# Recording the look-up steps of an alignment on GpSimd in two operations instead of on VectorE in one

### Which function is being tuned?

```python
D = sqrt(max(|a_j|^2 + |b_i|^2 - 2 a.b, 0))
R[j, i] = D[j, i] + min(R[j-1, i], R[j, i-1], R[j-1, i-1])
# walk back from the last cell: diagonal, up or left, whichever R is smallest
# expanded[j] = sum of the context rows i that the path pairs with token j
x = x + expanded
```

### Which lines change?

GpSimd records the steps of all chunks but the last two. It has no form here of the one VectorE instruction, so it subtracts first and adds the constant to the result in a second instruction, which waits for the first. As `Nk` is one tile and the reader is now on another engine, `runs` of VectorE waits on the semaphore `b_step` until the record before has been written. `record` of VectorE stays for the last two chunks, after the loop. What SyncE waits for is the same semaphore as before.

```diff
@@ block.gpsimd, after the constants
                     pool.memset(Hpath[:, T:T + 1], (S - 1) * STEP).then_inc(s_const, 1)
 
+                    def record(c):
+
+                        pool.wait_ge(b_run, c + 1)
+                        dst = dn_view[:, c * (2 * CHUNK * BI):c * (2 * CHUNK * BI) + CHUNK * BI]
+                        dst = dst.rearrange("p (c i) -> p c i", i=BI)
+                        ch.link(pool.tensor_tensor(dst, Nk[:, :, 0:BI], Nk[:, :, 1:BI + 1], ALU.subtract))
+                        pool.tensor_scalar(dst, dst, STEP, None, ALU.add).then_inc(b_step, 1)
+
+                    for c in range(CHUNKS - 2):
+                        record(c)
+
@@ block.vector, runs(c)
                         if c:
                             v.wait_ge(b_carry, 2 * c)
+                            v.wait_ge(b_step, c)
                         v.tensor_tensor_scan(Nk[:, :, :].rearrange("p c i -> p (c i)"),
@@ block.vector, the loop over rows
                         if r == 1 and k >= 2:
                             runs(k - 2)
-                        if r == 2 and k >= 2:
-                            record(k - 2)
```

### Where does the old version spend its time?

One profiled execution on the slowest core, in us unless ns is written; L12 is line 12 of the kernel. 1 busy time (PEld: TensorE's weight loads), 2 busy tenths in 40 slices (PEclk: granted clock), 3 DMA queues, 4 the chain that ended last, 5 costly groups with the idle time before them and its releaser, 6 DMA issues.

```text
span 817.6 us, 16161 instructions
## 1 busy us (share of the span) xinstructions
PE 739.2 (90%) x5740; PEld 580.0 (71%) x5740; DVE 647.0 (79%) x1348; ACT 439.1 (54%) x879; POOL 442.5 (54%) x379
## 2 busy tenths in 40 slices
PE   6975798887899989999989999898799999999997
PEld 4753454355578767888777887686688877888987
DVE  6856997988877999987999988989989794544342
ACT  4864786754545433655446556535456344554442
POOL 6000000011667776897878986767788786443343
PEclk9997999998899999999999999999999999999999
DMA  8759464953141111111111111101213201000000
GB/s 263 215 153 330 120 177 132 328 170 122 39 130 31 35 41 52 40 41 40 39 35 46 40 40 26 40 27 40 78 40 92 82 26 50 1 26 1 27 27 26
DMA packets 65722, 66.79 MB, mean 82 GB/s; under 512 B 13078, under 2 KB 54363, under 8 KB 65388
## 3 DMA queue, kind: packets, MB, share of 16 engines
q1 hardware_dynamic: 64972, 60.37, 25.0%
q10 hardware_dynamic: 672, 5.41, 1.9%
HBM read 51.41 MB, written 13.11 MB: 79 GB/s over the span
## 4 chain that ended last, share of the span: by engine, by line
PE 41%; DVE 21%; issue 9%; POOL 6%; ACT 2%; POOLq 0%; DVEq 0%; ACTq 0%
PE bank L1336 8%; PE bank L1128 6%; PE bank L1129 6%; PE bank L1130 6%; DVE d_acc L1946 4%; PE bank L1324 3%; PE bank L1270 2%; DVE d_xc L1963 2%; PE bank L1282 2%; DVE d_y L1983 2%; PE bank L1397 2%; DVE d_zs L1956 2%; PE bank L1399 1%; PE bank L1398 1%; POOL d_accq L1749 1%
## 5 line engine op out<-in xcount | busy, mean ns | idle before, releaser
L1946 DVE SCALAR_TENSOR_TENSOR d_acc<-bank,cw,d_acc 128x504 f32<-128x504 f32 (+2 forms) x192 | 140.7, 733 | 36.4 <-ACT d_acc L1547 31.1
L1718 POOL TENSOR_TENSOR d_steps<-d_da_s,tri 128x1024 fp32r<-128x1024 f32 x64 | 124.6, 1947 | 25.0 <-DVE d_da_s L1908 25.0
L1739 POOL TENSOR_TENSOR d_yg<-d_y,d_zs 128x512 f32<-128x512 f32 x64 | 84.1, 1314 | 83.9 <-DVE d_y L1983 83.9
L1336 PE MATMUL bank<-w_out,d_yg 128*128 128x256 f32 x512 | 128.0, 393 | 0.2
L1730 POOL TENSOR_TENSOR d_M<-d_decay,d_G 128x512 f32<-128x512 f32 x64 | 88.4, 1381 | 28.4 <-ACT d_decay L1560 14.9
L1336 PEld LDWEIGHTS bank<-w_out,d_yg 128*128 128x128 f32 x512 | 92.3, 190 | 14.7 <-POOL d_yg L1739 0.5
L1759 POOL TENSOR_TENSOR d_steps<-d_th,d_steps 128x256 fp32r<-128x256 f32 x72 | 52.9, 758 | 72.1 <-ACT d_steps L1642 70.2
L1547 ACT ACTIVATE d_acc<-bank,cb,cw 128x512 f32<-128x512 f32 x64 | 49.7, 776 | 71.7 <-PE bank L1130 71.6
L1705 POOL MEMSET d_gate<- 128x4 f32 x1 | 0.1, 109 | 157.1 <-POOLq L341 157.1
L1567 ACT ACTIVATE d_th<-d_acc 128x512 f32<-128x512 f32 x64 | 40.4, 631 | 81.4 <-DVE d_acc L1946 81.3
L2087 DVE TENSOR_TENSOR d_th<-d_th,bank 128x512 f32<-128x512 f32 x32 | 21.9, 686 | 73.7 <-PE bank L1384 62.2
(11 more groups left out here) (315 smaller groups left out, 1876.0 us busy)
## 6 DMA issues: line engine op xcount, KB each, us to landing
cr<-in_ctx_dram SPq DMA_DIRECT2D x32, 512.0 KB, 5.0
d_w_tile<-w_low SPq DMA_DIRECT2D x64, 256.0 KB, 2.6
w_raw<-in_L_attn_W_in_dram ACTq DMA_DIRECT2D x2, 2128.0 KB, 16.7
w_low<-a_ct SPq DMA_DIRECT2D x16, 256.0 KB, 4.4
w_in<-e_pair SPq DMA_DIRECT2D x16, 256.0 KB, 4.2
e_pair<-a_ct SPq DMA_DIRECT2D x9, 256.0 KB, 2.9
X<-in_x_dram SPq DMA_DIRECT2D x4, 512.0 KB, 7.8
distances<-a_ds SPq DMA_DIRECT2D x16, 128.0 KB, 3.4
```

Of the source, the lines that this page charges most:

```text
L1336: mm = pe.matmul((p_o0, p_o1)[t // 2][:, half(t)], lhsT=yg[:, i % 2, P * t:P * t + P], rhs=w_out[:, c, :], start=(c == 0 and t % 2 == 0), ...
L1718: pool.tensor_tensor(steps[:, i % 2], da_s[:, g % 2, :, 2 * c:2 * c + 2].rearrange("p q (h o) -> p q h o", o=1).broadcast_to([P, 2 * GT, 2 ...
L1739: pool.tensor_tensor(yg[:, i % 2], y1[:, i % 2], zs[:, i % RING], ALU.mult).then_inc(sm["yg_done"], 1)
L1946: ins = v.scalar_tensor_tensor(a, p_x[:, :].rearrange(AL, t=T)[:, :, 0:T - back], cw[:, i % CT, k:k + 1], a, ALU.mult, ALU.add)
```

### How long did it take before?

| what | value |
|---|---|
| median of 3 runs | 816.22 us (815.87 to 819.82) |
| the profiled execution's own time | 819.29 us |
| its span | 817.6 us |
| busy, share of the span: PE, DVE, ACT, POOL | 90%, 79%, 54%, 54% |
| one chunk, from a `near` (L613) at 86.37 us to the next at 89.78 us | 3.41 us |
| from the `near` at 89.78 us to the `runs` scan (L621) at 90.62 us | 0.84 us |
| one `runs` scan (L621), 128x260 fp16 | 678 ns |
| one `record` (L630), 128x256 fp16, the one at 88.31 us | 0.40 us |
| POOL idle between its last set-up instruction and 174.90 us | 157.1 us |
| a POOL TENSOR_TENSOR of 128x256 fp32 (L1759, in a later phase) | 758 ns |
| a POOL TENSOR_SCALAR of 32x256 fp32 (L391, set-up) | 0.85 us |
| VectorE's wait for the table (DMA) before the first look-up at 140.88 us | 3.29 us |

### What happened to the run time?

The kernel now needs 0.55% more time.

The kernel became slower: 822.76 us against 816.77 us (medians of 6 runs each), a ratio of 1.0055 with a 95% interval of 1.0034 to 1.0076. The profiled span went from 817.6 to 822.2 us.

The account below looks back on a forecast made before the run. Between 70 and 135 us VectorE's own order was taken as the bound; removing 17 records would save 3.2 us at most, limited by the TensorE and ScalarE loop to 17 x 0.11 = 1.9 us; forecast 814.3 us, range 812.3 to 816.6.

Parts of the forecast that it names:

- GpSimd is empty there: In the recurrence between 70 and 135 us, GpSimd was taken to have no other work beside its two new operations.
- about 1.8 us against 2.6 us of room: GpSimd's two operations per chunk: about 0.76 + 0.85 us, some 1.8 with waits; 2.6 us before the next scan needs the tile.
- the loop through TensorE and ScalarE: From near tile to look-up scan to the near tile two chunks on: 3.30 us a chunk, limiting the gain to 1.9 us.
- the 3.2 us of the records themselves: In VectorE's order, 17 records leave, each costing 0.19 us rather than its row's 0.40: 3.2 us at most.
- a delay of the stage carries through: After the recurrence, the table, 63 look-ups and warm-up matmuls, starting on the 52nd look-up, were to move along; no separate size.
- The strongest way to a slower kernel: At the look-up scan: GpSimd needs 1.5 us per operation, a chunk takes 3.75 us, 5.8 us more, 822 us; slower 0.07.

### Why was the prediction wrong?

The prediction was 814.3 us, a small gain. The kernel became slower, 822.76 us against 816.77 us, as VectorE is held while GpSimd reads SBUF, the on-chip memory in which both find these tiles.

**The main cause.** Each row of the alignment's recurrence is a minimum of two pieces of R, its table of path costs, and a scan over two tiles, so every VectorE instruction there has two SBUF inputs. GpSimd's subtract, which starts while VectorE goes from one row to the next, stretched a scan from 0.35 to 0.69 us, and its add of the constant stretched the next minimum from 0.22 to 0.38 us. That is 0.50 us lost, for a record (the step that the change moved) that had cost VectorE 0.19 us. A chunk went from 3.41 to 3.72 us, which over 16 chunks is 4.9 us of the 6.0 us that the kernel lost. With the two GpSimd instructions replaced by memsets, which only write, the scan took 0.35 us again and the kernel 814.75 us, against 818.79 us for the kernel before beside it. With the records back on VectorE and the same two GpSimd instructions on private tiles that nobody waits for, the scan took 0.76 us and the kernel 829.27 us against the same 818.79. So it is neither the shared tile nor the new wait, but GpSimd's reading beside two-input instructions of VectorE. With GpSimd running one subtract of twice the width on such private tiles, the scan took 1.18 us and ended 0.15 us after the subtract: it is held until GpSimd is through, not slowed evenly.

**The step that failed.** The prediction said that GpSimd is empty there, and costed its two instructions by their own length alone, about 1.8 us against 2.6 us of room. The length was about right (0.61 + 0.85 us, 1.55 us with the gap, done 1.4 us before the next look-up scan), but what they do to their neighbour was left out: a term put at nothing without a reason, which measured 0.50 us a chunk. The trace before could have told it. In the mixer, one line of VectorE with two SBUF inputs appears at 195.35 us, where GpSimd is idle, and at 260.08 us, where it is not; VectorE's timeline of the kernel before:

```profile
195.35 0.29 DVE L1877 SCALAR_TENSOR_TENSOR d_dtn<-d_dtv 128x128 f32<-128x128 f32 x1
...
260.08 1.23 DVE L1877 SCALAR_TENSOR_TENSOR d_dtn<-d_dtv 128x128 f32<-128x128 f32 x1
```

And GpSimd's timeline of the kernel before, at the second place:

```profile
259.88 1.27 POOL L1749 TENSOR_TENSOR d_accq<-d_accq,d_ysq 128x512 f32<-128x512 f32 x1
```

The same 128x128 instruction takes 0.29 us and 1.23 us, and the long one ends 0.16 us after GpSimd's (261.15 us). "SBUF — State Buffer" of the Trainium skill, section "Who interferes with whom", states it as a rule: "A DVE instruction with two SBUF inputs contends with a GpSimd instruction that reads SBUF, not with one that only writes it" (DVE is VectorE). The traces agree on both halves: 0.69 us beside the subtract, 0.35 us beside the memset.

That it matters whether both inputs lie in SBUF shows in the mixer of the kernel before. Two lines of VectorE have the same operation and shape there, but `d_zs` reads one of its inputs from a bank of PSUM, where TensorE puts its results, and `d_xc` reads both from SBUF (64 executions each, shortest, median and longest in ns):

```profile
L1956 DVE SCALAR_TENSOR_TENSOR d_zs<-d_zth,bank x64: 675/677/680, 204.3 to 674.9; 128x512 f32<-128x512 f32 x64
L1963 DVE SCALAR_TENSOR_TENSOR d_xc<-d_th,d_acc x64: 681/956/1992, 204.9 to 676.1; 128x512 f32<-128x512 f32 x64
```

GpSimd was at work during 58 of the 64 rows of `d_zs`, and none of them grew. The 14 rows of `d_xc` that met nothing of GpSimd's took 0.68 to 0.69 us, and the longest of the others 1.99 us.

**What held.** The prediction took the loop through TensorE and ScalarE, from the `near` tile of a chunk to the direction code that its look-up scan needs, for the limit of the gain: 3.30 us a chunk, 1.9 us in all, rather than the 3.2 us of the records themselves. With GpSimd writing only, a chunk took 3.31 us, the look-up scan started 0.04 us after its code ended, and the stage took 2.1 us less. So for a helper that doesn't disturb VectorE the sum was right for this stage; the whole kernel then gained 4.0 us, which the sum doesn't give. That a delay of the stage carries through to the matmuls that warm TensorE up for the next phase held too: they began 5.5 us later.

**The strongest way to a slower kernel, as it was named,** was a GpSimd pair so slow (1.5 us each) that the look-up scan waits for it, 822 us. The time came out near that figure, but by another mechanism, so the agreement is luck: no wait for the record occurred, and GpSimd had 1.4 us to spare.

**What stays open.** Outside the stage the profiles differ by a few microseconds. The first look-up scan came 0.66 us later than before (74.11 in place of 73.45), ahead of GpSimd's first record. The 24 warm-up matmuls took 7.40 us before and 8.66 us after, at a mean granted TensorE clock of 0.77 and 0.64 of full speed; with the memsets they took 8.63 us at 0.65, so GpSimd's reads aren't needed for it. From its first `d_yg` (a product that GpSimd makes) to its last, the mixer took 462.6 us before, 460.0 us after, and 459.2 to 459.5 us in the three other kernels. Only one execution of the kernel before was profiled, and it took 819.29 us against a median of 816.77, so its long mixer may be its own. Why the clock and the mixer differ no run here shows.

### What carries over to other kernels?

An idle GpSimd isn't free for a VectorE that is bound by its own order: count its instructions that read SBUF as time taken from every VectorE instruction with two SBUF inputs that meets them, and look in the trace whether some with one input are held too. Before moving such work, look in the trace for one line of VectorE that occurs both with GpSimd idle and with GpSimd reading, and compare the two durations. And price the gain by the gap that closes between starts, with the second-nearest path as its limit, not by the duration of the moved row.

### What did the runs show of the hardware that was not expected?

- A 64-element scan took 0.35, 0.69 (or 0.76) and 1.18 us beside no GpSimd read, a 0.61 us subtract and a 1.04 us one. In the two runs in which GpSimd worked on tiles of its own, the scan ended 0.15 us after the subtract (92.13 against 91.98 us; 89.38 against 89.23 us). "SBUF — State Buffer" of the Trainium skill, section "SBUF: two separate sides", calls the port pair that the two share "an exclusive lock, not a bandwidth split"; for the two-input subtract the trace agrees, with 1.18 us where a halved rate would give 0.70.
- For GpSimd's one-input add of the constant the hold is shorter than its row. After the change the add runs from 86.83 to 87.68 us, but the minimum beside it ended at 87.30, and the scan at 87.34 took its usual 0.35 us. The same section has the pair held for the whole instruction; by these rows it isn't, if GpSimd's row can be trusted to that end, and here the measurement decides.
- The holding goes both ways: with the records on VectorE and GpSimd's two instructions on tiles of their own, the record began 0.02 us ahead of GpSimd's add (92.05 and 92.07 us) and kept its 0.39 us, and the add took 1.08 instead of 0.85 us.
- GpSimd's one-input instruction of 128x256 fp16 took longer by its row (0.85 us) than its two-input subtract of that shape (0.61 us), both beside VectorE's two-input work; no run shows them alone.
- Some VectorE instructions with one SBUF input are stretched as well. In the mixer of the kernel before, a TENSOR_SCALAR took 0.23 us with GpSimd idle and 1.21 us beside GpSimd, whose row ends 0.07 us ahead of it. Why this one is held and `d_zs`, with one input from SBUF and one from PSUM, isn't, no run here isolates. VectorE's rows and then GpSimd's:

```profile
198.00 0.23 DVE L1886 TENSOR_SCALAR d_dte<-d_dtd 128x128 f32<-128x128 f32 x1
...
270.60 1.21 DVE L1886 TENSOR_SCALAR d_dte<-d_dtd 128x128 f32<-128x128 f32 x1
```

```profile
270.45 1.29 POOL L1749 TENSOR_TENSOR d_accq<-d_accq,d_ysq 128x512 f32<-128x512 f32 x1
```
